# Output weights split in the projection's last group, attention stages reordered, kept key and value parts stored by GpSimd

### What is the reference?

```python
xn = _layernorm(x, axis=-1)
x = x + _L0_attn_ref(xn, Wqkv, bqkv, Wo, bo) + _L0_ffn_ref(xn, A_w, B_w, Wq_w, keys)

# attention
q, k, v = split(xn @ Wqkv + bqkv)             # each 2 x 2048 x 512
attn = softmax(q @ k.T / sqrt(512)) @ v
attn_out = attn @ Wo + bo                     # 512 -> 2048
# gated block: top 16 of 64 experts, softmax of their scores as gates
gate = top_k_softmax((xn @ Wq_w.T) @ keys.T, 16)
ffn_out = (gate * (xn @ A_w.T)) @ B_w.T * 2   # 512 -> 2048
```

### Which lines change?

The parts of the output weights for both O0 and O1 are made in the last group of phase A, one part (128 x 512) beside each of its 56 items: GpSimd loads the blocks and stores the parts to `split_scratch`, ScalarE copies the high part, VectorE makes the low part and the block sums. O0 and O1 then load finished parts like the other output stages, and the weight work of GpSimd in S0 to V1 is gone. The stores of kept key and value parts move from SyncE's queue to GpSimd's. In the attention, probabilities are split one item ahead, the last products of a stage are taken in two portions, bias rows and raw keys have other places and orders, the last stage swaps its two sets of PSUM banks, and the last two quarters are stored tile by tile.

```diff
+SPLIT_TILES = 32
+
+
+def out_home(w, i):
+    return SPLIT_TILES + w * 14 + i
...
+PIECES = ("b21", "b22", "b11", "b12")
+OUT_PARTS = [("b21", 2), ("b22", 5), ("b11", 0), ("t3", 1), ("t2", 4), ("t4", 3), ("t1", 6)]
+OUT_PIECE = {"b21": "b21", "b22": "b22", "b11": "b11", "t3": "b12", "t2": "b11", "t4": "b21", "t1": "b22"}
+OUT_SUMS = {3: ("b22", "b12"), 4: ("b12", "b11"), 5: ("b21", "b11"), 6: ("b22", "b11")}
...
+    def out_piece(u, name):
+
+        i = (PIECES.index(name) - u) % len(PIECES)
+        return rows[:, 0, i * W:(i + 1) * W]
+
+    def out_split(n):
+
+        return rows[:, 1, n % 2 * 2 * W:(n % 2 + 1) * 2 * W].rearrange("p (h w) -> p h w", h=2).bitcast(F32R)
+
+    def out_sums(n):
+
+        return n // NPARTS * len(OUT_SUMS) + min(max(n % NPARTS - 2, 0), len(OUT_SUMS))
...
+        def out_high(n):
+            u, k = n // NPARTS, n % NPARTS
+            if k == 0:
+                act.wait_ge(s_uload, 16 * (u + 1))
+            if k == 1:
+                act.wait_ge(s_uload1, 48 * (u + 1))
+            if k in OUT_SUMS:
+                act.wait_ge(s_usum, out_sums(n))
+            wait(act, s_ust[n % 2], 16 * (n // 2))
+            nc.scalar.activation(out_split(n)[:, 0, :], out_piece(u, OUT_PIECE[OUT_PARTS[k][0]]), ACT.Copy
+                                 ).then_inc(s_uhi, 1)
...
+                    if not more:
+                        out_high(idx * IPI + s)
...
+        def out_low(n):
+            dve.wait_ge(s_uhi, n + 1)
+            parts = out_split(n)
+            nc.vector.tensor_tensor(parts[:, 1, :], out_piece(n // NPARTS, OUT_PIECE[OUT_PARTS[n % NPARTS][0]]),
+                                    parts[:, 0, :].bitcast(F32), ALU.subtract).then_inc(s_ulo, 1)
+
+        def out_sum(n):
+            u, k = n // NPARTS, n % NPARTS
+            if k not in OUT_SUMS:
+                return
+            name, other = OUT_SUMS[k]
+            if k == 3:
+                dve.wait_ge(s_uload1, 48 * (u + 1))
+            else:
+                dve.wait_ge(s_usum, out_sums(n) - 1)
+            if k == 4:
+                dve.wait_ge(s_ulo, u * NPARTS + 3)
+            target = out_piece(u, OUT_PIECE[OUT_PARTS[k][0]])
+            op = ALU.add if k == 4 else ALU.subtract
+            nc.vector.tensor_tensor(target, out_piece(u, name), out_piece(u, other), op).then_inc(s_usum, 1)
...
+                    if not more:
+                        n = idx * IPI + s
+                        out_low(n)
+                        if n + 1 < UNITS * NPARTS:
+                            out_sum(n + 1)
...
+        def load_piece(u, name):
+            kt, col = u % (D // P), (int(name[2]) - 1) * (C // 2) + u // (D // P) * W
+            source = (Wo if name[1] == "1" else B_T)[kt * P:(kt + 1) * P, col:col + W]
+            pool.dma_start(out_piece(u, name), source).then_inc(s_uload if name == "b21" else s_uload1, 16)
+
+        def store_part(n):
+            u, product = n // NPARTS, OUT_PARTS[n % NPARTS][1]
+            kt, w = u % (D // P), u // (D // P)
+            tile = out_home(w, 2 * product + kt // 2)
+            pool.wait_ge(s_ulo, n + 1)
+            pool.dma_start(split_scr[tile, :, :, kt % 2 * W:(kt % 2 + 1) * W].rearrange("h p c -> p h c"),
+                           out_split(n).bitcast(F32)).then_inc(s_ust[n % 2], 16)
+
+        pool.wait_ge(s_amv, len(OWN_AT) + NTOK * (NG - 1))
+        for name in ("b21", "b22", "b11", "b12"):
+            load_piece(0, name)
+        for n in range(UNITS * NPARTS):
+            u, k = n // NPARTS, n % NPARTS
+            store_part(n)
+            if u + 1 < UNITS:
+                if k in (3, 5):
+                    pool.wait_ge(s_usum, out_sums(n + 1))
+                for name in {3: ("b21",), 5: ("b22", "b12"), 6: ("b11",)}.get(k, ()):
+                    load_piece(u + 1, name)
+
+    def weights_kept(engine):
+        for i in range(2):
+            engine.wait_ge(s_ust[i], 16 * (UNITS * NPARTS // 2))
...
-    P_BANK = [BANK_A, BANK_B, BANK_A, BANK_B, BANK_A, BANK_B, BANK_A]
+
+    def bank_set(w, q):
+
+        return (BANK_A, BANK_B)[(q + (w == NQ - 1)) % 2]
...
-        return t in ((0, 1) if kind == "O" else (0, BATCH))
+        return kind != "O" and t in (0, BATCH)
...
+        if kind == "S" and t == BATCH:
+            return (q_raw, p1_part)[i % RING // 2][:, i % 2 * 2:i % 2 * 2 + 2, :]
...
-        def keep(n):
-            slot = n % RING
-            sp.wait_ge(b_lo, SPLITS.index(n) + 1)
-            for half, r in enumerate((r_hi, r_lo)):
-                sp.dma_start(split_scr[home(n), half], r[:, slot, :].bitcast(F32)).then_inc(b_keep[slot], 16)
-
-        def keep_before(n):
-            while KEPT["next"] < len(SPLITS) and SPLITS[KEPT["next"]] < n:
-                keep(SPLITS[KEPT["next"]])
-                KEPT["next"] += 1
...
-                if kind == "O":
-                    sp.wait_ge(b_qlo, 2 * (t + 3))
-                    if i >= 2:
-                        sp.wait_ge(b_lo, order - 2 + 1)
-                    if PRODUCTS[i // 2][1][0] == "t":
-                        sp.wait_ge(b_wst, 16 * 16)
+                if i < RING and t == BATCH and kind == "S":
+                    if i < 2:
+                        sp.wait_ge(b_qlo, 2 * (t + 1))
+                    else:
+                        sp.wait_ge(b_zt, z_done(t - 1))
                 elif i < RING and t == BATCH:
-                    quarter = (C11, C21)[i // 2]
-                    sp.wait_ge(b_st[quarter], 16 * (2 if kind == "S" else 3))
+                    sp.wait_ge(b_st[(C11, C21)[i // 2]], 16 * 3)
                 else:
                     wait(sp, b_lo, order - RING + 1)
                 src = source(n)
                 sp.dma_start(raw_tile(n).rearrange("p a w -> p (a w)").rearrange("p (a w) -> p a w", a=src.shape[1]),
                              src).then_inc(b_raw[slot], 16)
-                keep_before(n - RING + 1)
                 return
-            keep_before(n - RING + 2)
+            if kind == "O" and t == 0 and i == 0:
+                first.weights_kept(sp)
...
-        store(NQ - 1, C12)
-        store(NQ - 1, C22)
+        for j in range(QT):
+            sp.wait_ge(b_oev, (NQ - 1) * EVS + EV[6] + 2 * j + 2)
+            for c in (C12, C22):
+                base, col = out_rows(NQ - 1, c)
+                sp.dma_start(out[base + j * P:base + (j + 1) * P, col:col + W], out_tile(NQ - 1, c, j)
+                             ).then_inc(b_st[c], 16)
...
+            if t == 0 and k == 0:
+                first.weights_kept(act)
...
+                if i + 1 < LEN["V"]:
+                    high_probability(t, 2 * i + 2)
+                    high_probability(t, 2 * i + 3)
...
-                for k in (2 * i, 2 * i + 1):
-                    if not (t >= 2 and k < 2):
-                        high_probability(t, k)
-                if t % 2 == 1 and i in (2, 3, 6, 7):
-                    m = {2: 0, 3: 2, 6: 4, 7: 6}[i]
-                    take_z(t, m)
-                    take_z(t, m + 1)
+                if t == 0 and i == LEN["V"] - 1:
+                    high_probability(1, 0)
+                    high_probability(1, 1)
+                if t % 2 == 1 and i in (3, 4, 7):
+                    for m in {3: (0, 1), 4: (2, 3), 7: (4, 5, 6, 7)}[i]:
+                        take_z(t, m)
...
-        def weight_piece(name):
-
-            piece = {"b11": (1, 0), "b12": (1, 2), "b21": (2, 0), "b22": (2, 2)}[name]
-            return attn[:, piece[0], piece[1]:piece[1] + 2, :]
-
-        def load_weights(kt):
-            for name in ("b11", "b12", "b21", "b22"):
-                source = (Wo if name[1] == "1" else B_T)[kt * P:(kt + 1) * P, (int(name[2]) - 1) * HN:int(name[2]) * HN]
-                wait(pool, b_wst, 16 * 4 * kt)
-                pool.dma_start(weight_piece(name), source.rearrange("p (a w) -> p a w", a=2)).then_inc(b_wld, 16)
-
-        def sum_weights(kt):
-            b11, b12, b21, b22 = (weight_piece(n) for n in ("b11", "b12", "b21", "b22"))
-            pool.wait_ge(b_wld, 16 * 4 * (kt + 1))
-            nc.gpsimd.tensor_tensor(b12, b22, b12, ALU.subtract).then_inc(b_wsum, 1)
-            pool.wait_ge(b_wsum, 4 * kt + 1)
-            nc.gpsimd.tensor_tensor(b11, b12, b11, ALU.add).then_inc(b_wsum, 1)
-            pool.wait_ge(b_wsum, 4 * kt + 2)
-            nc.gpsimd.tensor_tensor(b21, b21, b11, ALU.subtract).then_inc(b_wsum, 1)
-            nc.gpsimd.tensor_tensor(b22, b22, b11, ALU.subtract).then_inc(b_wsum, 1)
-            pool.wait_ge(b_wsum, 4 * kt + 4)
-            for name, of in (("b22", 1), ("b11", 2), ("b12", 3), ("b21", 4)):
-                pool.dma_start(sum_scr[of - 1, kt * P:(kt + 1) * P, :].rearrange("p (a w) -> p a w", a=2),
-                               weight_piece(name)).then_inc(b_wst, 16)
+        def keep(kind, t, i):
+            n = number(kind, t, i)
+            slot = n % RING
+            pool.wait_ge(b_lo, SPLITS.index(n) + 1)
+            for half, r in enumerate((r_hi, r_lo)):
```

(152 more changed lines are left out.)

43 lines of the change are left out of this document (15 added, 28 removed).

### What did one profiled run look like?

One profiled execution on the slowest core, in us unless ns is written; L12 is line 12 of the kernel. 1 busy time (PEld: TensorE's weight loads), 2 busy tenths in 40 slices (PEclk: granted clock), 3 DMA queues, 4 the chain that ended last, 5 costly groups with the idle time before them and its releaser, 6 DMA issues.

```text
span 2845.2 us, 32373 instructions
## 1 busy us (share of the span) xinstructions
PE 2691.4 (95%) x11728; PEld 2193.4 (77%) x11728; DVE 1893.2 (67%) x2251; ACT 972.6 (34%) x1261; POOL 508.0 (18%) x374
## 2 busy tenths in 40 slices
PE   6998999999999999999878989989999999999998
PEld 4776878878887888888766877877778878787777
DVE  6966875567646776455557496695784857648586
ACT  3552326522472323223234333333332233222311
POOL 1010000000000000000247421323323242233440
PEclk9999999999999999999989999999999999999999
DMA  7698756455654463324877659578677685756775
GB/s 297 208 358 256 246 179 198 132 174 178 200 186 141 141 207 119 104 95 157 330 274 290 236 200 361 200 249 313 256 285 265 219 305 202 279 208 245 283 250 198
DMA packets 258273, 641.99 MB, mean 226 GB/s; under 512 B 26176, under 2 KB 50880, under 8 KB 253888
## 3 DMA queue, kind: packets, MB, share of 16 engines
q1 hardware_dynamic: 212656, 502.48, 51.0%
q0 software_dynamic: 19600, 73.41, 6.9%
q10 hardware_dynamic: 25856, 63.99, 6.5%
HBM read 484.59 MB, written 155.21 MB: 225 GB/s over the span
## 4 chain that ended last, share of the span: by engine, by line
PE 76%; DVE 8%; DMA 6%; issue 4%; ACT 2%; POOL 1%; SPq 1%; ACTq 0%; DVEq 0%; POOLq 0%
PE psum L752 36%; PE psum L1801 12%; PE psum L1803 12%; PE psum L1802 12%; PE psum L687 2%; DVE part_out L2231 1%; DMA split_scratch<-r_lo 1%; DVE prob L2156 1%; POOL part_out L2051 1%; DMA r_lo<-split_scratch 1%; DMA w_raw<-t_scratch 1%; DMA stat_scratch<-mv 1%; DMA part_out<-x 1%; DVE r_lo L2120 1%; ACT w_hi L487 1%
## 5 line engine op out<-in xcount | busy, mean ns | idle before, releaser
L813 DVE TENSOR_TENSOR w_lo<-w_raw,w_hi 128x1024 fp32r<-128x1024 f32 x224 | 274.2, 1224 | 432.3 <-ACT w_hi L487 432.2
L487 ACT ACTIVATE w_hi<-w_raw 128x1024 fp32r<-128x1024 f32 x224 | 237.5, 1060 | 776.9 <-PE psum L752 686.0
L752 PE MATMUL psum<-w_hi,s_hi 128*128 128x512 f32 x896 | 350.8, 391 | 17.3 <-DVE w_lo L813 16.4
L752 PE MATMUL psum<-s_hi,w_hi 128*128 128x512 f32 x896 | 352.8, 394 | 11.7 <-DVE s_lo L818 6.7
L752 PE MATMUL psum<-s_hi,w_lo 128*128 128x512 f32 x896 | 351.3, 392 | 0.0
L752 PE MATMUL psum<-s_lo,w_hi 128*128 128x512 f32 x896 | 351.1, 392 | 0.0
L752 PE MATMUL psum<-w_hi,s_lo 128*128 128x512 f32 x896 | 349.7, 390 | 0.0
L752 PE MATMUL psum<-w_lo,s_hi 128*128 128x512 f32 x896 | 349.6, 390 | 0.0
L1801 PE MATMUL psum<-p_hi,r_hi 128*128 128x512 f32 x512 | 211.4, 413 | 55.6 <-DVE p_lo L2161 30.3
L1996 POOL TENSOR_TENSOR run_sum<-run_sum,prob 128x512 f32<-128x512 f32 x98 | 165.3, 1687 | 315.3 <-ACT prob L1647 307.2
L752 PEld LDWEIGHTS psum<-w_hi,s_hi 128*128 128x128 f32 x896 | 168.7, 188 | 57.2 <-DVE w_lo L813 17.3
(11 more groups left out here) (196 smaller groups left out, 5146.9 us busy)
## 6 DMA issues: line engine op xcount, KB each, us to landing
r_hi<-split_scratch SPq DMA_DIRECT2D x180, 512.0 KB, 3.7
r_lo<-split_scratch SPq DMA_DIRECT2D x180, 512.0 KB, 4.9
w_raw<-t_scratch SPq DMA_DIRECT2D x128, 512.0 KB, 4.0
w_raw<-W_blocks SPq DMA_DIRECT2D x96, 512.0 KB, 3.8
split_scratch<-r_hi SPq DMA_DIRECT2D x60, 512.0 KB, 7.2
split_scratch<-r_lo SPq DMA_DIRECT2D x60, 512.0 KB, 8.0
part_out<-x POOLq DMA_DIRECT2D x28, 1024.0 KB, 14.0
out<-part_out SPq DMA_DIRECT2D x28, 1024.0 KB, 8.8
```

The source lines that it names most:

```text
L487: nc.scalar.activation(w_hi[:, s % RAW], w_raw[:, s % RAW], ACT.Copy).then_inc(s_whi, 1)
L752: mm = pe.matmul(psum[:, bank, :], stationary, moving, start=(k == 0 and n == 0 and not chained), stop=(k == HK - 1 and n == 2), skip_grou ...
L813: nc.vector.tensor_tensor(w_lo[:, s % RAW], w_raw[:, s % RAW], w_hi[:, s % RAW].bitcast(F32), ALU.subtract).then_inc(s_wlo, 1)
```

### How long did it take before?

| what | value |
|---|---|
| median of 3 runs | 2850.82 us (2848.02 to 2853.05) |
| profiled execution, its time | 2847.05 us |
| profiled execution, its span | 2845.2 us |
| TensorE (PE) busy | 2691.4 us, 95% |
| TensorE weight load (PEld) busy | 2193.4 us, 77% |
| VectorE (DVE) busy | 1893.2 us, 67% |
| ScalarE (ACT) busy | 972.6 us, 34% |
| GpSimd (POOL) busy | 508.0 us, 18% |
| chain that ended last | PE 76%, DVE 8%, DMA 6%, issue 4%, ACT 2% |

### What happened to the run time?

New time over old: 0.9647, so faster.

The changed kernel takes 2748.89 us (median of 4 runs, 2746.14 to 2755.0), the kernel before 2849.93 us beside it. The ratio is 0.9647 with a 95% interval of 0.9627 to 0.9668: 101 us faster, nearly twice the 55 us that were forecast.

What follows compares the result with a forecast made beforehand. Where the change acts, not TensorE alone was taken as the bound; in both output stages VectorE was the limit. Terms 30 + 20 + 10 - 5 gave about 55 us gained: 2795 us, between 2764 and 2828.

Steps and rivals of the forecast that it cites:

- the last stores: At the kernel's end: the last stores, cut into tiles, give perhaps 5 us.
- one term of 5 us: Reordered bias and fetches: 5 us gained; the order of the probabilities is not mentioned.
- the forecast's four windows: Stretches of 50 us: projection 223 matmuls, early attention 128, first output stage 184, second 162.
- VectorE as the limit of the first two output stages: Both output stages: VectorE is the limit; 28 subtractions, 42 us, go, and TensorE gets back about 30 us.
- GpSimd's sums beside VectorE: Early attention: sums and VectorE's maxima slow each other; without the sums half the loss returns, about 20 us.
- The stores through GpSimd's queue: Early attention: GpSimd now issues the kept parts' stores, one reason that only half the loss returns; no separate size.
- The price in the projection: Projection's last group: added copies, subtractions and sums mostly fit beside full TensorE; 5 us charged for lost overlap.
- the feared stall of ScalarE: Projection's last group: copies wait for slow stores, 1.5 us in 56 steps, 84 us, ending near 2880; slower: 0.09.

### Why was the prediction wrong?

**The main cause.** The change is 101 us faster because TensorE stops waiting in three places, each worth about 30 us: in the first two output stages (28.0 us) for VectorE, which split the output weights there; in the first four attention stages (28.5 us), for VectorE beside GpSimd's sums of weights and for the weights' transfers; and in the six later value stages (31.8 us) for the probabilities' parts, which were made too late. The last one was not in the forecast. These are sizes by place. By edit they overlap: the probabilities' order, taken out alone, costs 35.2 us in the later value stages and 12.0 us in the first four, and GpSimd's weight work, put back, costs the first four 31.4 us.

**The step that failed.** The forecast gave the reordered stages, beside the last stores, one term of 5 us and spoke only of bias rows and fetches; the order of the probabilities stood at nothing, without a reason. Measured, the six later value stages alone give back 31.8 us. With the probabilities' order alone taken out of the changed kernel it took 2792 us in place of 2749, and those six stages went from 283.7 to 318.9 us. The kernel before had shown it: TensorE's largest wait in its attention and output stages, in sum, was 30.3 us for the probabilities' low part, in ten stops. Seven of the ten stops, 22.2 us, lie one or two to a stage in the six later value stages, and none of the forecast's four windows held one of these. The other terms came near: 30 us forecast and 28.0 measured in the first two output stages, 20 and 28.5 in the first four attention stages, 5 and 3.2 for the last stores, a charge of 5 and 3.8 for the projection. A further 12.1 us came in the third and seventh output stages, for which there was at most the same 5 us.

**A stop costs more than the list of waits shows.** In the seventh value stage of the kernel before TensorE stood 3.15 us and then ran at the lower granted clock, 1.2 GHz, with its matmuls 0.43 us apart in place of 0.23, which cost 1.65 us more. That stage took 49.2 us and now takes 44.4.

**Terms do not add.** The order alone, put into the kernel before, gave 13 us and not 43: in the third to fifth value stage the waits for probabilities (3.0, 4.3 and 5.9 us) were replaced by longer ones (5.2, 6.5 and 9.7 us), loads of the next parts standing on SyncE's queue behind stores of parts. The first two of these three are freed when the output weights' parts are no longer made and stored just before them; with the stores of kept key and value parts put back on SyncE's queue they stay free, the two stages at 44.4 and 51.4 us. The last of the three is freed by those stores going through GpSimd's queue. A share of the order's 43 us can thus be booked under the weights as well.

**VectorE as the limit of the first two output stages: right.** Forecast 30 us, measured 28.0. With 14 subtractions of VectorE put back in each stage, and no other work, both went from 77.6 to 87.3 us, with VectorE working 80 of 87 us. That is 19.5 of the 28.0 us; the copies, loads and stores left out of this test are the candidates for the rest, which is not shown.

**GpSimd's sums beside VectorE: right in kind, 20 us forecast for stages that gained 28.5.** With the stores of kept key and value parts on SyncE's queue, so that none stands behind a sum, GpSimd's whole weight work put back made the four early stages 31.4 us longer. With the sums and only one load 24.8 us stayed, 15.5 of them in the three stages where VectorE's operations ran beside the sums: at the worst place 2.8 us each in place of 0.7. The forecast missed the other side, some 9 us in the first score stage, where TensorE's stop began before the first sum, with the DMA engines full (share 1.02 to 1.04); that the load caused it is argued from this order of events. In the change itself this stage gained only 1.7 us, since the stores' move to GpSimd's queue cost it 7.5. The Trainium skill, "SBUF — State Buffer", section "SBUF: two separate sides", says that a VectorE operation with two inputs in SBUF and a GpSimd operation that reads SBUF take one pair of ports in turn, the loser standing still. The traces agree: VectorE's maxima end about as often as the sums beside them, 2.8 us apart, while its additions with one input in PSUM took 0.68 us on average in an output stage in which GpSimd worked 16.6 us.

**The stores through GpSimd's queue: no part of the gain.** Put back on SyncE's queue they left the time at 2749.0 us. The fifth value stage and the score stage behind it lost 11.5 us, the four early stages gained 9.4. The same page of the Trainium skill warns, in the box on "The 'DVE blocks DMA' trap", that VectorE, while it runs an operation in a mode that takes two ports, as an f32 copy within SBUF can, holds up transfers issued by GpSimd. This case hardly tries that: of VectorE's 1062 operations in the attention and output stages 1014 are of the kind TENSOR_TENSOR, and none is a copy. No loss shows: the stores landed in 6.2 and 7.7 us (medians of high and low parts), on SyncE's queue in 7.2 and 8.1.

**The price in the projection: right.** 5 us were charged and 3.8 paid, and the feared stall of ScalarE did not come: the parts' stores landed in 4.0 us (median), and a buffer came round again only after two of the group's 56 items, 11.6 us.

**Small parts, from the traces alone.** The third output stage had a stop with 4.6 us between the starts, while GpSimd's bias additions ran beside VectorE; they are elsewhere now and the stop is gone. The stop of 5.2 us between the last two output stages is gone too, where the change took the other set of PSUM banks. The end after the last matmul is 3.2 us shorter. Together 15 us, none of it tried alone; the forecast had 5 us for the end and 5 for all that was reordered.

### What carries over to other kernels?

Before costing a change, cut the trace at each stage's first matmul and hold equal stages beside each other: a stage that takes 49.2 us where its matmuls fill 44.4 shows a stop that a window of 50 us mixes with its neighbours, or leaves out. Take the list of TensorE's waits as the budget, and ask of each item which part of the change touches it. Where two waits end at about the same time, taking one away only shows the other, so the gains of the parts of a change need not add up.

### What did the runs show of the hardware?

VectorE's operations of 128x512 with both inputs in SBUF took 2.8 us beside GpSimd's sums of 128x1024, and 0.69 us without. A stop of TensorE of 3.4 us was followed by matmuls 0.43 us apart in place of 0.23 in three value stages of the kernel before, and by none in a fourth; with the order taken out of the changed kernel it was the last value stage that had none. Moving 64 stores of 512 KB from one queue to another changed where TensorE waited, by 11.5 us in one place and 9.4 us in another, and not the time.
